# Attention turns unscaled residual sums for the router, scales the logits, chooses experts on logits, and the next rank makes the gates

### Which function is being tuned?

```python
x = x + attention(rmsnorm(x, norm1_scale), ...)
# moe(rmsnorm(x, norm2_scale), router_W, router_b, W1, b1, W2, b2), E = 8, TOPK = 2:
probs = softmax(xf @ router_W + router_b, axis=-1)
topk_probs, topk_idx = top_k(probs, TOPK)
topk_probs = topk_probs / topk_probs.sum(axis=-1, keepdims=True)
for eid in range(E):
    # the tokens that chose eid, at most CAPACITY of them
    h = gelu(xf[tok] @ W1[eid] + b1[eid]) @ W2[eid] + b2[eid]
    out = out.at[tok].add(gate[:, None] * h)
```

### Which lines change?

The router works on the residual sum itself. TensorE transposes core.a1 as soon as VectorE has written it; the factor rms2 is multiplied onto the 8 logits of a token afterwards. The multiplication of a1 into r2 stays, for the rows in memory, but ScalarE does it after its copy of the transposed sums. rms2 gets a column for each step, so GpSimd no longer waits for r2. The choice of the experts is made on the logits, without softmax, and its first part moves to pass 8. The gates are made in the second rank: with d the second largest logit minus the largest, the first gate is 1 / (1 + exp(d)) and the second is exp(d) times the first.

In attention (r2_t is renamed a1_t in the bank plan too; removed tiles and semaphores are left out):

```diff
                     pool.wait_ge(sig["sums_ready"], j + 1)
-                    if j >= 1:
-                        pool.wait_ge(sig["r2_ready"], j)
-                    pool.tensor_tensor(rms2[:], ...)
+                    pool.tensor_tensor(rms2[:, j, :], ...)
...
# ScalarE
-            def exp_logits(k): ...
...
-                j = i - 2
-                if within(j):
-                    act.wait_ge(sig["rms2_ready"], j + 1)
-                    if j >= 2:
-                        ring.await_filled(act, "r2_t", j - 2)
-                        act.wait_ge(r2_stored[j % 2], 16 * (j // 2))
-                    for b in range(BATCH):
-                        last = nc.scalar.activation(r2[j % 2][:, b, :], core.a1[:, b, j, :], ACT.Copy, scale=rms2[:, b:b + 1])
-                    last.then_inc(sig["r2_ready"], 1)
...
-                    copy_out(r2_t[:], "r2_t", i - 2, core.norm2[:])
-                    if i - 2 == S - 2:
-                        exp_logits(0)
+                    copy_out(a1_t[:], "a1_t", j, core.norm2[:])
+                    act.wait_ge(sig["rms2_ready"], j + 1)
+                    if j >= 2:
+                        act.wait_ge(r2_stored[j % 2], 16 * (j // 2))
+                    for b in range(BATCH):
+                        last = nc.scalar.activation(r2[j % 2][:, b, :], core.a1[:, b, j, :], ACT.Copy, scale=rms2[:, j, b:b + 1])
+                    last.then_inc(sig["r2_ready"], 1)
...
# VectorE
-            def shift_logits(k): ...
             def choose(k):
                 here = choice_parts[k]
+                ring.await_emptied(vec, "logits", here.stop - 1)
+                logits = by_step(core.logits[:])[:, :, here, :]
+                bias = core.router_bias[:].unsqueeze(1).unsqueeze(1).to_broadcast(list(logits.shape))
+                link(nc.vector.tensor_tensor(logits, logits, bias, ALU.add))
-                (exp_done, sum, reciprocal, product)
-                top_two(nc, link, part, ...)
-                (sum of the tops, reciprocal, two products into moe_gates)
+                top_two(nc, link, logits, ...)
...
+                    vec.wait_ge(sig["rms2_ready"], j + 1)
                     ring.await_filled(vec, "logits", j)
                     ins = nc.vector.tensor_tensor(
                         core.logits[:, j:TILES:S, :], ring.bank("logits", j)...,
-                        spread(core.router_bias[:], BATCH, inner=False), ALU.add)
+                        spread(rms2[:, j, :], MOE_EXPERTS), ALU.mult)
                     ring.empty(ins, "logits", j)
                     if j == S - 3:
-                        ring.await_emptied(vec, "logits", j)
-                        shift_logits(0)
-                    if j == S - 2:
                         choose(0)
                     if j == S - 1:
-                        ring.await_emptied(vec, "logits", j)
-                        shift_logits(1)
                         choose(1)
...
# TensorE
-                    pe.wait_ge(sig["r2_ready"], i - 2)
-                    turn("r2_t", i - 3, lambda b: r2[(i - 3) % 2][:, b, :])
+                    ring.await_emptied(pe, "wo", i - 3)
+                    turn("a1_t", i - 3, lambda b: core.a1[:, b, i - 3, :])
```

In rank (only the second one, which has a capacity):

```diff
+        else:
+            @block.scalar
+            def _(act):
+                act.wait_ge(apart_ready, 1)
+                nc.scalar.activation(odds[:], apart[:], ACT.Exp).then_inc(odds_done, 1)
...
# VectorE, behind L651
+            else:
+                nc.vector.tensor_tensor(apart[:], core.tops[:, 1, :], core.tops[:, 0, :], ALU.subtract).then_inc(apart_ready, 1)
             vec.wait_ge(core.rank_loaded, 16 * 2)
             vec.wait_ge(counted, 1)
...
# VectorE, behind the four groups of L699 to L703
+            else:
+                vec.wait_ge(odds_done, 1)
+                link(nc.vector.tensor_scalar(whole[:], odds[:], 1.0, None, ALU.add))
+                link(nc.vector.reciprocal(core.moe_gates[:, 0, :], whole[:]))
+                nc.vector.tensor_tensor(core.moe_gates[:, 1, :], odds[:], core.moe_gates[:, 0, :], ALU.mult)
             vec.wait_ge(tokens_done, 1)
```

More of the change, by code:

```diff
@@ L619, in rank @@
         tanh = s.sb("tanh", [P, 2, TILES])
+        apart, odds, whole = (s.sb(n, [P, TILES]) for n in ("apart", "odds", "whole"))
+        apart_ready, odds_done = s.sem("apart_ready"), s.sem("odds_done")
         behind_ps, total_ps, token_ps, whose_ps = (s.ps(n) for n in ("behind_ps", "total_ps", "token_ps", "whose_ps"))
@@ L973, in plan @@
         for i in range(first, end):
-            for what, j in (("q_t", i - 1), ("r1_t", i + 1), ("r2_t", i - 3), ("wo", i - 2), ("logits", i - 3), ("out_t", i - 1)):
+            for what, j in (("q_t", i - 1), ("r1_t", i + 1), ("a1_t", i - 3), ("wo", i - 2), ("logits", i - 3), ("out_t", i - 1)):
                 if within(j):
@@ L1057, in _ @@
                     pool.wait_ge(sig["sums_ready"], j + 1)
-                    if j >= 1:
-                        pool.wait_ge(sig["r2_ready"], j)
-                    pool.tensor_tensor(rms2[:], sum_sq[:], half[:, 0:BATCH], ALU.pow).then_inc(sig["rms2_ready"], 1)
+                    pool.tensor_tensor(rms2[:, j, :], sum_sq[:], half[:, 0:BATCH], ALU.pow).then_inc(sig["rms2_ready"], 1)
                 j = i + 2
@@ L1085, in _ @@
             act.wait_ge(core.attention_loaded, 16 * 9)
-            def exp_logits(k):
-                act.wait_ge(sig["shifted"], k + 1)
-                here = choice_parts[k]
-                nc.scalar.activation(probs[:, :, here, :], by_step(core.logits[:])[:, :, here, :], ACT.Exp).then_inc(sig["exp_done"], 1)
             def values_gates(j, q):
@@ L1201, in rotary @@
                 nc.vector.tensor_tensor(two(sin_part), by_head, sin_of(i), ALU.mult).then_inc(sig["qk_read"], 1)
[L1203 to L1210 removed]
             def choose(k):
                 here = choice_parts[k]
[L1215 to L1228 removed]
+                ring.await_emptied(vec, "logits", here.stop - 1)
+                logits = by_step(core.logits[:])[:, :, here, :]
+                bias = core.router_bias[:].unsqueeze(1).unsqueeze(1).to_broadcast(list(logits.shape))
+                link(nc.vector.tensor_tensor(logits, logits, bias, ALU.add))
+                top_two(nc, link, logits, core.c("rev")[:, 0:MOE_EXPERTS],
+                        [by_step(core.moe_pick[q])[:, :, here, :] for q in range(2)],
+                        [tops[:, q, :, here] for q in range(2)], (same[:, :, here, :], first_of[:, :, here]))
             def state_after(j, c):
```

41 lines of the change are left out of this document (10 added, 31 removed).

### What does the profiler show before the change?

One profiled execution on the slowest core, in us unless ns is written; L12 is line 12 of the kernel. 1 busy time (PEld: TensorE's weight loads), 2 busy tenths in 40 slices (PEclk: granted clock), 3 DMA queues, 4 the chain that ended last, 5 costly groups with the idle time before them and its releaser, 6 DMA issues. The chain is left out here.

```text
span 841.4 us, 10790 instructions
## 1 busy us (share of the span) xinstructions
PE 556.7 (66%) x2860; PEld 414.7 (49%) x2860; DVE 385.1 (46%) x1192; ACT 282.3 (34%) x713; POOL 414.9 (49%) x444
## 2 busy tenths in 40 slices
PE   4897877883357879982396977337667187787720
PEld 3644766661235658761274755223223175676610
DVE  5781334331457669738311211278643044343327
ACT  5653333331143576631131313033434032232210
POOL 5217556544776551100466663247776045645540
PEclk9999899997567889965599897755767598989865
DMA  7151355441111110242111110242111222222228
GB/s 209 52 165 45 105 135 139 117 132 53 41 45 41 38 39 26 63 126 62 28 44 48 40 46 28 75 135 73 47 46 54 66 80 74 80 67 80 69 73 259
DMA packets 88518, 66.12 MB, mean 79 GB/s; under 512 B 10150, under 2 KB 80939, under 8 KB 88460
## 3 DMA queue, kind: packets, MB, share of 16 engines
q1 hardware_dynamic: 75596, 40.85, 17.1%
q0 software_dynamic: 11712, 24.04, 10.0%
q10 hardware_dynamic: 1152, 0.53, 0.2%
HBM read 36.63 MB, written 28.75 MB: 78 GB/s over the span
## 5 line engine op out<-in xcount | busy, mean ns | idle before, releaser
L1899 POOL DMA_INDIRECT ffn_pairs<-ffn_out,ffn_target x79 | 78.2, 990 | 81.1 <-ACT ffn_out L1980 42.5
L795 POOL DMA_INDIRECT ffn_rows<-norm_rows,core_gather_id x79 | 75.7, 958 | 58.7 <-issue 18.6
L299 POOL DMA_INDIRECT attn_back<-ffn_out_rows,core_back_slot x64 | 63.0, 984 | 34.3 <-issue 18.4
L1652 POOL DMA_INDIRECT expert_rows<-front_norm,front_slot_int x64 | 62.3, 973 | 27.9 <-issue 18.2
L1927 PE MATMUL ffn_gu_ps<-core_gate_up,ffn_rows_t 128*128 x158 | 50.4, 447 | 13.4 <-issue 8.3
L1481 POOL DMA_INDIRECT moe_pairs<-moe_out,core_scatter_id x40 | 39.4, 985 | 39.3 <-DVE moe_out L1566 29.5
L824 PE MATMUL ffn_gu_ps<-core_gate_up,ffn_rows_t 128*128 x158 | 46.2, 416 | 18.6 <-issue 11.1
L1542 ACT ACTIVATE moe_hid<-moe_hid_ps,core_b 128x320 f32<-128x320 f32 x64 | 31.7, 529 | 76.1 <-PE moe_hid_ps L1515 37.1
L893 DVE TENSOR_TENSOR ffn_hid<-ffn_gate,ffn_gu_ps 128x256 f32<-128x256 f32 (+1 forms) x40 | 16.7, 418 | 86.2 <-issue 63.2
L1992 DVE TENSOR_TENSOR ffn_hid<-ffn_gate,ffn_gu_ps 128x256 f32<-128x256 f32 (+1 forms) x40 | 16.7, 417 | 85.5 <-ACT ffn_gate L1973 50.3
L1515 PE MATMUL moe_hid_ps<-moe_rows_t,core_moe_w 128*128 128x320 f32 x128 | 42.5, 485 | 19.2 <-ACT moe_hid L1542 18.5
(11 more groups left out here) (275 smaller groups left out, 1353.7 us busy)
## 6 DMA issues: line engine op xcount, KB each, us to landing
ffn_rows<-expert_rows SPq DMA_DIRECT2D x79, 64.5 KB
ffn_out_rows<-ffn_out SPq DMA_DIRECT2D x39, 128.0 KB
core_moe_w<-in_w SPq DMA_DIRECT2D x8, 512.0 KB
moe_pairs<-core_zero SPq DMA_DIRECT2D x4, 1024.0 KB
front_pair<-moe_pairs SPq DMA_DIRECT2D x8, 512.0 KB, 5.0
last_pair<-ffn_pairs SPq DMA_DIRECT2D x8, 512.0 KB, 5.9
core_x<-in_x SPq DMA_DIRECT2D x8, 256.0 KB, 4.8
norm_rows<-front_norm SPq DMA_DIRECT2D x8, 256.0 KB, 2.2
```

The lines of the kernel that those rows point to most:

```text
L299: pool.indirect_dma_start(out=self.got[j % self.depth][:, k, b, :], out_offset=None, in_=self.rows, in_offset=bass.IndirectOffsetOnAxis(ap ...
L795: pool.indirect_dma_start(out=rows[i % ring][:, h, :], out_offset=None, in_=core.norm_rows, in_offset=bass.IndirectOffsetOnAxis(ap=core.ga ...
L1652: pool.indirect_dma_start(out=core.expert_rows, out_offset=bass.IndirectOffsetOnAxis(ap=slot_int[:, j, g:g + 1], axis=0), in_=norm[j % rin ...
L1899: pool.indirect_dma_start(out=core.ffn_pairs, out_offset=bass.IndirectOffsetOnAxis(ap=target[:, n:n + 1], axis=0), in_=out[q % deep][:, h, ...
```

### What were the times without the change?

| | |
|---|---|
| median of three runs | 755.39 us |
| span of the profiled execution, first to last instruction | 841.4 us |
| TensorE, VectorE, ScalarE busy in 240.0 to 372.0 us (attention's loop) | 108.19, 91.67, 68.00 us of 132.00 |
| VectorE busy in 372.0 to 389.9 us (attention's end) | 11.24 us of 17.90 |
| VectorE busy in 389.9 to 407.1 us (second rank) | 14.66 us of 17.20 |
| TensorE busy in 372.0 to 389.9 us | 8.35 us of 17.90 |

### What did the forecast say?

It took VectorE, last at the barrier behind attention, as the bound, with SyncE's zeros next. 2.5 us gained there less 0.8 us lost in the loop is 1.7: 755.4 to 753.7 us, range 750.4 to 756.9.

### Did it help?

Faster: a run takes 0.71% less time than it did.

The changed kernel takes 751.81 us (median of 20 runs, 743.88 to 757.28), the kernel before beside it on the same chip 756.22 us (20 runs, 751.0 to 758.82). The ratio is 0.9929, 95% interval 0.9904 to 0.9954: faster by 0.7%, 4.4 us between the medians. The ratio is taken over the fast runs alone, 15 of the changed kernel's 20, and the medians over all runs, which is why 4.4 us is 0.6% and not 0.7%. The forecast was 753.7 us and "within 0.3%" as the likeliest outcome. The range held the time; the size was under-forecast.

What follows compares the result with a forecast made beforehand.

Steps and rivals of the forecast that it cites:

- The choice on VectorE: Attention's end, last step: logits to the rank's table takes 3.64 us instead of 5.67, 2.0 us less.
- Router without r2: Attention's end: residual sum to logits takes about 5.3 us instead of 8.31, 3.0 us less.
- The first choice moved: First part's choice, from pass 9 to pass 8: step 7's residual sum and everything behind it about 0.45 us later.
- SyncE late next: Barrier behind attention: SyncE's store and zeros, with 3.2 us of slack, limit the gain there to 2.5 us.
- The gates in the rank: Second rank: three gate operations, about 0.8 us, fit a hole of 0.81 us before the lists; taken as nothing.
- r2 behind the copy in the loop: Attention's loop: ScalarE's r2 multiplications delay the exponential, making phi late in one pass of five; 0.8 us more.
- The third: Rival: ScalarE becomes late in the loop, before phi, up to 1.28 us in five passes; 759.3 us, slower; chance 0.12.
- The second: Rival: zeros are no limit at the barrier, or the loop gains; 750.4 us, faster; chance 0.17.
- The first: Rival: TensorE at its higher clock at attention's end, leaving no gain; 755.4 us, within 0.3%; chance 0.20.

Runs made afterwards that it cites:

- zeros_early: The changed kernel with all four 1 MB writes of zeros one pass earlier; 752.04 us, ratio 0.9956 to the kernel before.
- choice_alone: The kernel before with only softmax and gates out of attention (choice on logits, gates in the rank); 753.39 us, ratio 0.9972.
- router_alone: The changed kernel with softmax and gates back in attention and the first choice again in pass 9; 755.21 us, ratio 0.9997 to the kernel before.
- router_moved: router_alone with the first part's softmax and choice wholly in pass 8; 756.69 us, ratio 0.9998 to the kernel before.
- late_choice: The changed kernel with the first part's choice in pass 9 again; 753.27 us, ratio 0.9970 to the kernel before.
- before_zeros_early: The kernel before with its four writes of zeros one pass earlier; 754.98 us, ratio 0.9998 to the kernel before.
- after_again: The changed kernel once more, unedited; 753.52 us, ratio 0.9947 to the kernel before.
- r2_early: The changed kernel with ScalarE's multiplication for r2 put back ahead of the heads' copy; 753.57 us, ratio 0.9961 to the kernel before.
- zeros_again: Repeat of zeros_early; 751.79 us, ratio 0.9972 to the kernel before.
- split_choice: The changed kernel with zeros one pass earlier and the first choice halved between passes 8 and 9; 751.80 us, ratio 0.9930 to the kernel before.

### Why was the prediction right, and where it was wrong?

- **The choice on VectorE, -2.0 us: right.** From the last logits to the last choice's end it is 346.65 - 343.38 = 3.27 us, with 0.38 for the barrier the 3.64 of the forecast. Where VectorE closes the changed block, in zeros_early, it waits 0.60 there instead of 0.38. Alone, in choice_alone, the part gave 1.84.
- **Router without r2, -3.0 us: right in the change** (8.31 to 4.74, and to 5.04 at the low level, 3.3 to 3.6 less: in the first profile the copy starts 2.0 us behind the sum, right behind the squares, where 2.7 had been taken), but 0.22 alone. The text named the first part's choice as a second limit "in the same place"; router_alone shows what that meant. That choice had to become shorter; router_moved and late_choice show that its place decides next to nothing as long as the zeros close the block.
- **The first choice moved, +0.45 us: right in kind, the size by chance.** The residual sum follows the choice without a gap (338.24 + 0.36, 338.64). Against late_choice that costs 0.66 us where the clock is mostly high; at the low level it is 0.2 (9.07 against 8.88 before). 0.45 lies between the two and is neither.
- **SyncE late next, 2.5 us at the barrier: right.** From step 6's sum the table comes 2.54 us sooner at the low level and, by the estimate above, 2.4 at the mostly high one. The wait of 2.95 us on VectorE and the 0.2 on SyncE are the rows that the text asked for (it had about 2.5), the table at "about 11 us" came at 10.96, and zeros_early and before_zeros_early confirm the cap. That the sum hit so closely is partly luck: in after_again the sum's delay was 0.2 us instead of 0.45, and the write of zeros before the last, which the text had "over before the last one starts", was not over and cost 0.28.
- **The gates in the rank, nothing: right.** 0.81 us as before.
- **r2 behind the copy in the loop, +0.8 us: this step failed.** It read one stalled pass of one profile as the kernel's own. The exponential does come later, by 1.16 us, as the text has it, but phi had 1.76 us to spare and keeps 0.59. In thirteen other profiles the loop takes 66.4 us, r2_early among them. Without that term the sum is 2.5 us, 752.9.
- **The total** was therefore 1.7 where 2.5 was derived, and 3.4 to 4.4 was measured. The 0.8 explains part; the rest is the 1 to 2 us that stay open. The time lies in the stated range because that reaches from 750.4 to 756.9, and "within 0.3%", held for the likeliest, did not come.
- **The rivals.** The third (ScalarE late in the loop) falls with the failed step, though phi keeps only 0.5 to 0.6 us in hand in most passes. The second (zeros no limit, or the loop gains) falls on both halves. The first had TensorE at the higher level for the last projection and router product; no profile of the fourteen has that (1.97 to 2.08 us and 1.88 us). But runs do divide by the clock one step earlier, 11.29 against 16.18 us for the same 62 products.

The Trainium skill (TensorE: Matmul & The Clock Gate, What's actually happening) warns that the same kernel shows different numbers of slow products from run to run. The two profiles of the changed kernel in the windows above agree: the stretch of 62 products took 11.30 us at 1.00 in one and 16.20 us at 0.59 in the other.

### What carries over to other kernels?

Before adding up what an engine saves ahead of a barrier, find the slack of whoever arrives second, and test it by moving only that work: here a 1 MB write took 2.3 of 4.9 us of the trace, and moving it a pass earlier cost nothing that the kernel before could show. Parts of a change that touch one engine's order are not additive in either direction; time them alone, and with the one they lean on. And one profile far from its kernel's median gives durations, but its stalls are not to be charged until a second profile repeats them.

### What was not expected of the hardware?

- TensorE's granted clock falls from 1.00 to 0.50 (2.4 to 1.2 GHz) near attention's end: in after_again 3.0 us after step 5's residual sum, in the changed kernel's own profile 16.5 us after it, after the same 66.4 us of loop at 1.00, in which TensorE was busy 61.93 and 61.99 us. In the 3.0 us ahead of the fall it was busy 2.10 us in after_again and 1.53 in the other. The step from 5 to 6 takes 16.2 or 11.3 us.
- A 1 MB write takes 5.6 us from issue to landing in the median of six profiles and 5.8 or 5.9 in three; five give none. Issued 5.43 us behind another, its issue alone took 1.69 us instead of 0.51, and the block ended 0.74 us later than with 6.08 us between the two.
- VectorE's idle time at the barrier was 0.38 us in the kernel before, before_zeros_early and router_alone, and 0.60 in choice_alone, zeros_early, zeros_again and split_choice, in all of which it came last. The latter four have an exponential of ScalarE's in the second rank, and they end on an operation of top_two (L276) instead of the products for the gates (L1227, L1224). Which of the two makes the 0.22 us, if either, wasn't tried.
